# Projections that multiply the kept high and low parts of their turned rows

### What is the reference?

```python
# graph layer 0 (two sub-layers, the second projects the first one's result)
x = layernorm(x)
q = x @ wq.T + bq; k = x @ wk.T + bk; v = x @ wv.T + bv; res = x @ wres.T + bres
# graph layer 2: eight heads
keys = einsum('nj,hjk->hnk', x, Wks); queries = einsum('nj,hjk->hnk', x, Wqs)
values = einsum('nj,hjk->hnk', x, Wvs)
# graph layer 3: h, a second projection, and two gates of x
h = x @ W_sa; other = x @ W_gcnb; gates = x @ Wa, x @ Wb
```

### Which lines change?

Where `xt` is given, `xtb` and its copy are left out. The loop's product multiplies the kept parts of the rows by a high and a low part of `w` (and of `wx`, the four extra columns), three fp32r matmuls in place of one fp32 matmul. ScalarE and VectorE make the two weight parts ahead of the loop. A product waits for the tile's low part. TensorE's loop over the tiles is written out straight (`straight`) in these stages.

```diff
+def straight(eng, count, body):
+    turns = [(i, i // 2, i % 2) for i in range(count)]
+    for i, t in enumerate(turns):
+        body(t, turns[i - 1] if i else None)
+    return turns[-1]
...
+        apart = xt is not None
+        ws = [st.sb(f"ws{part}", [P, DC, width], F32R) for part in range(2)] if apart else None
+        wxs = [st.sb(f"wxs{part}", wx.shape, F32R) for part in range(2)] if apart and extra is not None else None
...
-        xtb = [st.sb(f"xtb{u}", [P, DC, P]) for u in range(2)]
+        xtb = [st.sb(f"xtb{u}", [P, DC, P]) for u in range(2)] if not apart else None
...
             if bias is not None:
                 dve.wait_ge(w_in, 16 * n_loads)
+            if apart:
+                dve.wait_ge(w_high, 1)
+                if extra is not None:
+                    dve.tensor_tensor(wxs[1][:, :, :], wx[:, :, :], wxs[0][:, :, :].bitcast(F32), ALU.subtract)
+                dve.tensor_tensor(ws[1][:, :, :], w[:, :, :], ws[0][:, :, :].bitcast(F32), ALU.subtract).then_inc(w_low, 1)
             last = tiles(dve, NT, body)
...
                 pe.wait_ge(rows_ready[u], s + 1)
-                pe.wait_ge(xt_ready[u], s)
+                if not apart:
+                    pe.wait_ge(xt_ready[u], s)
...
-                pe.wait_ge(xt_ready[u], s + 1)
+                if not apart:
+                    pe.wait_ge(xt_ready[u], s + 1)
                 pe.wait_ge(prod_taken[u], s)
+                if apart:
+                    pe.wait_ge(kept_low, i + 1)
                 for c in range(DC):
-                    ins = pe.matmul(prod[u][:, 0:width], xtb[u][:, c, :], w[:, c, :],
-                                    start=(c == 0), stop=(c == DC - 1))
-                if extra is not None:
+                    if apart:
+                        ins = parts_product(pe, prod[u][:, 0:width], [x[:, c, bass.ts(i, P)] for x in xt],
+                                            [x[:, c, :] for x in ws], c == 0, c == DC - 1)
+                    else:
+                        ins = pe.matmul(prod[u][:, 0:width], xtb[u][:, c, :], w[:, c, :],
+                                        start=(c == 0), stop=(c == DC - 1))
+                if extra is not None and apart:
+                    for c in range(DC):
+                        ins = parts_product(pe, ring[u][:, 0:extra.shape[2]], [x[:, c, bass.ts(i, P)] for x in xt],
+                                            [x[:, c, :] for x in wxs], c == 0, c == DC - 1)
+                elif extra is not None:
...
-            product(tiles(pe, NT, body))
+            if apart:
+                pe.wait_ge(w_low, 1)
+            product((straight if apart else tiles)(pe, NT, body))
...
+            if apart:
+                act.wait_ge(w_in, 16 * n_loads)
+                if extra is not None:
+                    act.copy(wxs[0][:, :, :], wx[:, :, :])
+                act.copy(ws[0][:, :, :], w[:, :, :]).then_inc(w_high, 1)
...
-                act.wait_ge(prod_ready[u], s)
                 bank = turned[u][:, 0:D].rearrange("p (c n) -> p c n", c=DC)
-                act.copy(xtb[u][:, :, :], bank).then_inc(xt_ready[u], 1)
-                if xt is not None:
+                if not apart:
+                    act.wait_ge(prod_ready[u], s)
+                    act.copy(xtb[u][:, :, :], bank).then_inc(xt_ready[u], 1)
+                else:
                     act.copy(xt[0][:, :, bass.ts(i, P)], bank).then_inc(kept_high, 1)
```

More of the change, by code:

```diff
@@ L236, in project_stage @@
             st.sems(x) for x in ("rows_ready", "turn_ready", "xt_ready", "prod_ready", "prod_taken", "kept"))
+        w_high, w_low = st.sem("w_high"), st.sem("w_low")
         kept_high, kept_low, wc_high, wc_low, ring_ready, split_high = (st.sem(x) for x in (
```

### What does the profiler show before the change?

One profiled execution on the slowest core, in us unless ns is written; L12 is line 12 of the kernel. 1 busy time (PEld: TensorE's weight loads), 2 busy tenths in 40 slices (PEclk: granted clock), 3 DMA queues, 4 the chain that ended last, 5 costly groups with the idle time before them and its releaser, 6 DMA issues. The chain is left out here.

```text
span 2227.5 us, 39359 instructions
## 1 busy us (share of the span) xinstructions
PE 1730.7 (78%) x12785; PEld 1619.1 (73%) x12785; DVE 1444.0 (65%) x2748; ACT 1074.2 (48%) x1803; POOL 457.6 (21%) x524
## 2 busy tenths in 40 slices
PE   7896981899961747999999819999946785199991
PEld 4795881899961725899999719999944674199991
DVE  4655662688856566999999825655534696256663
ACT  2423320898840323676776506666623332066660
POOL 0101104111122001133232040101030352411114
PEclk9998995899985978999999859999978897599996
DMA  1261233466211401000000042522010220322402
GB/s 50 92 207 44 79 108 130 145 249 241 78 43 43 146 28 45 14 27 21 19 26 14 1 168 77 182 96 85 24 49 27 70 77 2 135 102 92 160 31 84
DMA packets 53411, 184.29 MB, mean 83 GB/s; under 512 B 9995, under 2 KB 26337, under 8 KB 45773
## 3 DMA queue, kind: packets, MB, share of 16 engines
q1 hardware_dynamic: 37100, 141.30, 18.2%
q0 software_dynamic: 16224, 41.91, 5.9%
HBM read 148.56 MB, written 34.61 MB: 82 GB/s over the span
## 5 line engine op out<-in xcount | busy, mean ns | idle before, releaser
L941 PE MATMUL expert_pup<-expert_rows_t,expert_up 128*128 128x128 f32 x4432 | 517.6, 277 | 8.0 <-issue 4.0
L941 PEld LDWEIGHTS expert_pup<-expert_rows_t,expert_up 128*128 128x128 f32 x4432 | 510.0, 194 | 9.8 <-issue 7.4
L1085 DVE TENSOR_TENSOR expert_down<-weights_down,expert_down 128x2048 fp32r<-128x2048 f32 (+1 forms) x95 | 202.3, 2129 | 175.5 <-ACT expert_down L1011 175.5
L58 PE MATMUL expert_pout<-expert_down,expert_h_t 128*128 128x256 f32 x702 | 206.2, 294 | 2.4 <-ACT expert_y L985 1.3
L60 PE MATMUL expert_pout<-expert_down,expert_h_t 128*128 128x256 f32 x702 | 198.3, 282 | 0.0
L59 PE MATMUL expert_pout<-expert_down,expert_h_t 128*128 128x256 f32 x702 | 198.3, 282 | 0.0
L1541 ACT CAST heads_att_t<-heads_turned 128x512 fp32r<-128x512 f32 (+1 forms) x352 | 131.8, 462 | 107.0 <-PE heads_turned L1489 107.0
L1118 POOL DMA_DIRECT2D slot_out<-expert_y x95 | 51.7, 544 | 638.6 <-ACT expert_y L985 440.4
L1011 ACT CAST expert_down<-weights_down 128x2048 fp32r (+1 forms) x95 | 168.2, 1771 | 13.8 <-PE expert_pout L60 13.8
L907 ACT COPY expert_up<-weights_up 128x1800 f32 (+2 forms) x95 | 160.5, 1689 | 1.6
L1611 DVE TENSOR_TENSOR heads_att_t<-heads_turned,heads_att_t 128x512 fp32r<-128x512 f32 (+1 forms) x352 | 158.7, 512 | 0.0
(11 more groups left out here) (317 smaller groups left out, 4092.3 us busy)
## 6 DMA issues: line engine op xcount, KB each, us to landing
weights_down<-in_w_down SPq DMA_DIRECT2D x24, 1024.0 KB, 4.9
weights_up<-in_w_up SPq DMA_DIRECT2D x16, 1028.0 KB, 4.9
weights_up<-in_w_up SPq DMA_DIRECT2D x8, 2048.0 KB, 7.7
att_adj<-in_adj_rows SPq DMA_DIRECT2D x22, 704.0 KB, 4.0
weights_up<-in_w_up SPq DMA_DIRECT2D x8, 1536.0 KB, 6.4
expert_rows<-slot_rows POOLq DMA_DIRECT2D x95, 128.0 KB, 2.3
slot_out<-expert_y POOLq DMA_DIRECT2D x95, 128.0 KB, 2.0
slot_rows<-zeros SPq DMA_DIRECT2D x10, 1024.0 KB, 10.7
```

The source lines that it names most:

```text
L58: pe.matmul(out, lh, rh, start=start, stop=False)
L941: ins = pe.matmul(pup[b][k][:, (m - m0) * P:(m - m0 + 1) * P], up[u][:, w:w + P], rows_t[u][:, c, :], start=(c == 0), stop=(c == DC - 1))
L1085: dve.tensor_tensor(low[:, :].unsqueeze(1), weights.down[:, bass.ds(side, 1), 0:KH * D], high[:, :].bitcast(F32).unsqueeze(1), ALU.subtrac ...
```

### How long did it take before?

| what | value |
|---|---|
| time, median of three runs | 2232.11 us |
| span of the profiled execution | 2227.5 us |
| TensorE matmuls busy | 1730.7 us (78%) |
| VectorE busy | 1444.0 us (65%) |
| ScalarE busy | 1074.2 us (48%) |
| `proj0`, 7.9 to 52 us | 44.1 us, TensorE 35.66, granted clock 1.00 |
| `proj1`, 167.5 to 203 us | 35.5 us, TensorE 28.28, granted clock 0.86 |
| `proj3`, 809.8 to 862 us | 52.2 us, TensorE 42.60, granted clock 0.86 |
| `proj4`, 1680.7 to 1722 us | 41.3 us, TensorE 34.52, granted clock 0.86 |

### What was predicted before the run?

TensorE and a ring of hand-overs were taken to bind the four stages almost equally. Loops win 11.6 us, set-up ahead of them costs 9.5, sum -2 us: 2230 us, 8 in 10 between 2225 and 2236.

### Did it help?

The kernel needs nearly the same time, 0.46% more.

| what | before | after |
|---|---|---|
| time, median | 2232.06 us (4 runs, 2229.5 to 2233.17) | 2241.19 us (4 runs, 2239.65 to 2241.49) |
| ratio, 95% interval | 1 | 1.0046 [1.0032, 1.0060] |
| span of the profiled execution | 2227.5 us | 2240.0 us |

The first two parts of the page of the changed kernel, three lines: TensorE has 110 more matmul records and about the same busy time, ScalarE 39 instructions fewer. (An fp32 matmul is two records in the trace; a matmul of fp32r, the type of the kept parts, is one.)

A forecast was written before the change was run, and what follows sets the result against it.

The forecast's parts named there:

- The cost of the set-up: Ahead of the four loops: weights' cast, subtraction and first product's wait for low rows add 2.7, 1.7, 2.0, 3.1: 9.5 us.
- The gain of the loops: In the four stages' loops: shorter products win 11.6 us, most per tile in the first stage, where TensorE alone bounds.
- The shorter product: In the loops' product: six fp32r records take 1.33 us instead of 1.72, so a tile wins at most 0.39.
- the 0.3 forecast: First stage, bounded by TensorE alone: 0.3 us won a tile over 11 tiles, 3.3 us.
- 0.2: Stages at 810 and 1681 us: the ring spans two tiles, so 0.39 off the product wins about 0.2 a tile.
- the ring: Hand-overs returning to every second product in the stages at 810 and 1681 us: 0.13 + 2.11 + 0.13 us plus the product.
- The removed ScalarE copy: In the loops: the copy left out was claimed to be off the path; no gain was counted for it.
- 0.8 us a stage: Start of the first stage and those at 810 and 1681 us, at low clock: 0.8 us more won each.
- The way to a slower time: Last stage's six small matmuls weight load bound, ring hides the product's gain, set-up stays: about 2238 us; slower had 0.17.

### Why was the prediction wrong?

The main cause of the slowdown is the work put ahead of the four loops, the set-up: ScalarE's cast of the weights and VectorE's subtraction that waits for it, and behind them the first product's wait for the rows' low part. Together they made the first products 10.3 us later (2.6, 1.9, 2.4 and 3.4 in the four stages), and the loops paid back only 0.5. Put alone into the kernel before, with its fp32 products, the weights' parts cost 6.3 us [4.2 to 9.8]; with their making left out, the changed kernel was 0.7 us from the kernel before.

- **The cost of the set-up was right.** It was put at 2.7 + 1.7 + 2.0 + 3.1 = 9.5 us ahead of the loops, the first product's wait included; the traces have 10.3.
- **The gain of the loops was the step that failed: 11.6 us forecast, 0.5 measured.** By stage 4.1, 1.5, 3.0 and 3.0 were forecast; 3.3, 0.0, 0.8 and -3.7 were measured, so that over half of what is missing is the last stage's. The shorter product itself came nearly as said: three fp32r matmuls of 512 columns start 0.23 us apart, against two records of 0.43 for one fp32 matmul. Over the same tiles at the high clock, the distance from one tile to the next fell from 1.97 to 1.71 us in the first stage, near the 0.3 forecast, but only from 1.18 to 1.16, 2.10 to 2.02 and 2.44 to 2.41 in the others, where 0.2 was counted for the two of 512 columns with two-part results.
- **Why 0.2 was too much there: two terms of the ring were wrong.** The forecast took the ring of hand-overs (ScalarE's cast of a product, VectorE's subtraction, rows and low part, then the next product but one) as 2.37 us besides the product, in both kernels, and let the product shrink by 0.39. In the kernel before, the ring ended for TensorE at the rows: transposes followed, and the product took ScalarE's copy without waiting for the low part. So in a tile of the third stage only 2.23 us passed from a product's end to the next but one, and the product started 0.01 us before the low part had ended. The change hangs the product on the low part, which made this 2.38; and from start to end the product shrank by 0.25 only, 1.88 to 1.63 us. That leaves 0.10 over two tiles, 0.05 a tile. With the product waiting for the high part only, at the same number and size of matmuls, tiles there stood 1.92 apart in place of 2.02 and the kernel came out 2.7 us above the one before. In the last stage six small matmuls of 0.11 us in place of four take most of what TensorE gains. The removed ScalarE copy was called off the path; it was the thing that a product could start from early.
- **0.8 us a stage was counted as won at the low clock; the last stage lost there.** Its clock rose 3 us after the first transposes before and 13 us after them in the changed kernel; three tiles of 4.17, 4.18 and 3.74 us took 4.9 us more than tiles at the high clock, where the kernel before had one of 3.43, 1.0 more. So 3.9 us were lost there in place of 0.8 won, most of what is missing in that stage. It is not the main cause of the slowdown: with eleven extra matmuls while TensorE waited, which kept the clock up in the loops of the last two stages, the changed kernel was still 7.7 us behind the kernel before with the same matmuls, and its first products 8.6 us.
- **The way to a slower time was named, at 2238 us**: the ring hides the product's gain and the set-up stays, with the four small matmuls of the last stage become six. That is in the main what happened, at 2241, though the first stage kept its gain and the longer stretch at the low clock was not foreseen; it was given 0.17, and the range ended at 2236.

What stays open is how the loss divides between the set-up, the wait and the clock. Taking out the set-up and taking out the wait overlap in what they bring: either one brings the time within 3 us of the kernel before, and the wait was not tried alone in the kernel before. With the wait taken out, executions with a mean granted clock of 0.881 and over took 2224.85 to 2230.46 us, those of 0.879 and under 2233.21 to 2235.85. The profiles differ by more than the medians, 12.5 us, of which the stages hold 8.4 and code that did not change 4.0; and the stretches at the low clock behind the loops (1.5 us in each of the last two stages) were there in some profiles and not in others.

The Trainium skill, "TensorE: Matmul & The Clock Gate", section "Wait — 56ns, not 53.3ns?", gives 426.7 ns between the starts of matmuls of 512 columns at the low clock and 215.7 ns at the high one. The trace has 0.43 and 0.23 us for the fp32r products: the first agrees, the second is somewhat above.

### What carries over to other kernels?

When an operand is split into parts so that a faster product can use it, count when the slowest of the parts is ready: a copy that looks redundant may be the early start, and each operation added to a ring of hand-overs is paid at every turn of it, while a shorter matmul only helps where TensorE ends last. Work ahead of a loop of eleven tiles is not hidden only because it is small: 2.3 us of cast and subtraction against 0 to 0.3 us gained a tile. Where TensorE waits for loads at the start of a stage and the first tiles run at half speed, a few matmuls into an unused bank are worth trying first: they made the kernel before 7.4 us faster [4.2 to 9.1].

### What did the runs show of the hardware?

- How long the clock stayed low at the start of the last stage's loop differed with what TensorE ran then, in one profile of each kernel: from the first transposes 3 us (the kernel before) and 6 us (with the set-up alone) with fp32 products; 13 us (the changed kernel), 13 us (without the wait for the low rows) and 9 us (without the set-up) with three-part products and six matmuls of four columns a tile; 7 us with the small ones moved away. TensorE was busy for 12.68 of the 13.26 us in the changed kernel.
- A matmul of four columns takes 0.11 us from start to start at the high clock and 0.21 at the low one; in a row of 66 of them the clock fell and stayed low for 13.7 us, the last 4 of them in matmuls of 512 columns. The Trainium skill, "TensorE: Matmul & The Clock Gate", section "LDWEIGHTS (loading the stationary operand)", gives the load's columns divided by 1.2 in ns, by which 107 ns is an estimate for 128 columns. The distance agrees at the high clock and is twice that at the low one; the trace's own records of these loads are longer, 0.19 and 0.33 us, and no run shows that the load is what sets the distance.
